# One chunk of lookahead in the attention loop of a fused transformer layer

## What was changed

The two matmuls that read a chunk's tile move into a function, and are listed one chunk later: the score matmul, exponential and mask of chunk kc+1 are listed before the reading matmuls of chunk kc. What is left in the list is flushed after the last chunk. All instructions, buffers and waits' values are otherwise built as before.

```diff
+                        pend = []
+
+                        def flush_av(kc, pb, dep_sem, dep_val):
+                            sc.wait("tensor", dep_sem, dep_val)
+                            sc.op("tensor", lambda E, pb=pb, kc=kc, hb=hb, KCg=KCg: E.matmul(
+                                psY[hb][:], V[hb][:, ts(kc, 128)], pb[:],
+                                start=(kc == 0), stop=(kc == KCg - 1)), est)
+                            av_done[kc] = sc.op("tensor", lambda E, pb=pb, kc=kc, KCg=KCg: E.matmul(
+                                psSum[:], onesc_sb[:], pb[:],
+                                start=(kc == 0), stop=(kc == KCg - 1)), est)
+
                         for kc in range(KCg):
...
                                 dep_sem, dep_val = esv, v_m
-                            sc.wait("tensor", dep_sem, dep_val)
-                            sc.op("tensor", lambda E, pb=pb, kc=kc, hb=hb, KCg=KCg: E.matmul(
-                                psY[hb][:], V[hb][:, ts(kc, 128)], pb[:],
-                                start=(kc == 0), stop=(kc == KCg - 1)), est)
-                            av_done[kc] = sc.op("tensor", lambda E, pb=pb, kc=kc, KCg=KCg: E.matmul(
-                                psSum[:], onesc_sb[:], pb[:],
-                                start=(kc == 0), stop=(kc == KCg - 1)), est)
+                            pend.append((kc, pb, dep_sem, dep_val))
+                            if len(pend) > 1:
+                                flush_av(*pend.pop(0))
+                        while pend:
+                            flush_av(*pend.pop(0))
                         av_last[h] = av_done[KCg - 1]
```

## What the kernel has to compute

```python
qkv = einsum('bte,fe->btf', layernorm(x), W_qkv)       # then rope on q and k
scores = einsum('bhqd,bhkd->bhqk', q, k) / sqrt(128)
attn = softmax(where(tril, scores, NEG_MIN), axis=-1)
x = x + einsum('bhqk,bhkd->bhqd', attn, v) @ W_proj.T
h = layernorm(x)
x = x + ((silu((h @ gate_w.T) * gate_s) * ((h @ up_w.T) * up_s)) @ down_w.T) * down_s
```

## Where the time went without the edit

| what | value |
|---|---|
| time, median of 2 runs | 9975.44 us (9921.12 to 10029.76) |
| the profiled execution's own time | 10030.5 us |
| its span (slowest core) | 10028.7 us |
| TensorE (PE) busy | 5879.5 us, 59% |
| ScalarE (ACT) busy | 1313.1 us, 13% |
| VectorE (DVE) busy | 1760.5 us, 18% |
| attention phase, from 2515 to 6610 us | 4095 us, PE busy 2227.7 us in it |
| granted TensorE clock in that phase | 0.50 of full speed |

### Profiler output for the unedited kernel

One profiled execution on the slowest core, in us unless ns is written; L12 is line 12 of the kernel. 1 busy time (PEld: TensorE's weight loads), 2 busy tenths in 40 slices (PEclk: granted clock), 3 DMA queues, 4 the chain that ended last, 5 costly groups with the idle time before them and its releaser, 6 DMA issues.

```text
span 10028.7 us, 60635 instructions; the slowest of 8 cores (9893.8 to 10028.7 us)
## 1 busy us (share of the span) xinstructions
PE 5879.5 (59%) x20864; PEld 2082.6 (21%) x20864; DVE 1760.5 (18%) x3476; ACT 1313.1 (13%) x1796; POOL 1509.8 (15%) x2622
## 2 busy tenths in 40 slices
PE   1256887842445555555555555566366666666957
PEld 1122333321000000010101011023122222322423
DVE  4433451111221111111100101113200000000001
ACT  3400000000111222222222222201100000000000
POOL 7800004489000000000000000003300000000000
PEclk9997888865555555555555555567688888888978
DMA  4443122133101001100110000023422222225676
GB/s 152 149 111 88 65 65 60 65 100 112 33 21 36 23 20 36 27 21 21 27 31 27 27 18 27 26 57 99 130 33 38 32 38 37 33 38 94 80 143 109
DMA packets 686699, 589.27 MB, mean 59 GB/s; under 512 B 543041, under 2 KB 567618, under 8 KB 668994
## 3 DMA queue, kind: packets, MB, share of 16 engines
q0 software_dynamic: 500128, 274.89, 15.9%
q1 hardware_dynamic: 61346, 226.61, 7.0%
q10 hardware_dynamic: 124928, 83.89, 3.4%
HBM read 545.35 MB, written 165.68 MB: 71 GB/s over the span
## 4 chain that ended last, share of the span: by engine, by line
PE 57%; ACT 11%; DVE 10%; DMA 8%; issue 6%; POOL 5%; SPq 2%; another core or an unknown queue 2%; ACTq 0%; DVEq 0%; POOLq 0%
PE p1ps L348 12%; ACT p2PT L482 9%; PE p2psY L493 7%; PE p2psS L476 7%; PE p4ps L688 7%; PE p2psSum L496 7%; PE p4ps L694 6%; PE p5ps L769 6%; DMA p4uw<-upC 4%; POOL s_kT L56 3%; PE p3ps L558 2%; DVE p2PT L488 2%; DVE p2SR L503 2%; SPq L56 2%
## 5 line engine op out<-in xcount | busy, mean ns | idle before, releaser
L493 PE MATMUL p2psY<-p2PT,p2V 128*128 128x512 bf16 x1280 | 749.3, 585 | 1527.3 <-DVE p2PT L488 777.8
L348 PE MATMUL p1ps<-p1W,p1lnT 128*128 128x512 bf16 x5120 | 1213.6, 405 | 351.1 <-DMA p1lnT<-s_ln1ownT 112.7
L482 ACT ACTIVATE p2PT<-p2psS,negc_sb 128x512 bf16<-128x512 f32 x1280 | 881.9, 689 | 3198.6 <-PE p2psS L476 3198.6
L688 PE MATMUL p4ps<-p4lnT,p4gw 128*128 128x512 bf16 x2816 | 766.9, 397 | 701.4 <-DMA p4uw<-upC 701.4
L476 PE MATMUL p2psS<-p2QT,p2KT 128*128 128x512 bf16 x1280 | 776.5, 607 | 83.9 <-DMA p2QT<-s_qT 68.4
L488 DVE TENSOR_TENSOR p2PT<-p2PT,p2MK 128x512 bf16<-128x512 bf16 x512 | 217.7, 425 | 3313.4 <-ACT p2PT L482 3313.4
L694 PE MATMUL p4ps<-p4lnT,p4uw 128*128 128x512 bf16 x2816 | 757.2, 393 | 0.0
L496 PE MATMUL p2psSum<-p2PT,onesc_sb 128*1 128x512 bf16 x1280 | 748.0, 584 | 0.0
L348 PEld LDWEIGHTS p1ps<-p1W,p1lnT 128*128 128x128 bf16 x5120 | 525.9, 103 | 1038.6 <-issue 681.5
L769 PE MATMUL p5ps<-p5H,p5dw 128*128 128x512 bf16 x2816 | 612.2, 381 | 130.0 <-DMA p5H<-s_h 130.0
L56 POOL DMA_DIRECT2D s_y<-p2YS x64 | 34.6, 540 | 4075.3 <-DVE p2YS L511 3535.7
(11 more groups left out here) (82 smaller groups left out, 3909.7 us busy)
## 6 DMA issues: line engine op xcount, KB each, us to landing
p5dw<-downC POOLq DMA_DIRECT2D x32, 1408.0 KB, 13.1
p0x<-x_kv SPq DMA_DIRECT2D x32, 1024.0 KB, 6.3
p1lnT<-s_ln1kvT SPq DMA_DIRECT2D x64, 512.0 KB, 13.3
p4gw<-gateC POOLq DMA_DIRECT2D x44, 512.0 KB, 6.9
p4uw<-upC POOLq DMA_DIRECT2D x44, 512.0 KB, 8.6
s_h<-p4hb POOLq DMA_DIRECT2D x44, 512.0 KB, 3.1
p5H<-s_h SPq DMA_DIRECT2D x88, 256.0 KB, 12.8
p0x<-x_own SPq DMA_DIRECT2D x16, 1024.0 KB, 6.4
```

The costliest lines, as they stand in the source:

```text
L348: v_mm = sc.op("tensor", lambda E, grp=grp, f=f, lhs=lhs, ec=ec: E.matmul(psP1[grp * 4 + f][:], lhs, W_sb[:, ec * 2048 + f * 512: ec * 204 ...
L482: v_e = sc.op("scalar", lambda E, pb=pb, sb=sb: E.activation(out=pb[:], in_=sb[:], func=AF.Exp, bias=negc0_sb[:]), ess)
L493: sc.op("tensor", lambda E, pb=pb, kc=kc, hb=hb, KCg=KCg: E.matmul(psY[hb][:], V[hb][:, ts(kc, 128)], pb[:], start=(kc == 0), stop=(kc == ...
L688: v_mm = sc.op("tensor", lambda E, gl=gl, ec=ec, t=t: E.matmul(psP4[t][:], gl, LNT[:, ec * 2048 + t * 512: ec * 2048 + (t + 1) * 512], sta ...
```

## On the chip

Faster: a run takes 20.7% less time than it did.

| what | before | after |
|---|---|---|
| time, median of all runs of the comparison | 10035.49 us (10 runs) | 8085.47 us (7894.09 to 8229.68, 12 runs) |
| ratio | 1 | 0.7926, 95% interval 0.7858 to 0.7995 |
| the profiled execution's own time | 10030.5 us | 7940.5 us |
| span of the slowest core | 10028.7 us | 7938.8 us |
| first to last score matmul | 4081.0 us | 2044.5 us |

What follows compares the result with a forecast made beforehand. It took TensorE's serial wait for exponential and mask as the bound: 1525 us from the order gave about 8450 us, 614 less about 100 from the clock gave 7940, and idle gaps made it 8000 us, range 7780 to 8470.

Steps and rivals of the forecast that it cites:

- 1527.3 us of idle time: Attention phase: TensorE's serial loop idles 1527.3 us before the first reading matmul, half for the mask, half for the exponential.
- the order alone is worth 1525 us: Attention loop at clock 0.50: hiding the wait saves 822 us on unmasked chunks plus 703 us on masked ones.
- the clock may rise: TensorE in the attention phase: with the gaps gone, the clock may rise from 0.5 to 1.00, another 614 us.
- a chunk takes about 0.96 us, masked 1.22: Attention loop at the high clock: matmuls of 0.28 us, delay about 1.35 us (masked 1.88), another 614 us saved.
- the slow start of each head: Attention phase, after each gap between heads: a slow start takes about 100 us off the 614 us clock gain.
- The gap between heads stays.: Attention phase, between heads: the change leaves TensorE's gap as it was, with no gain counted.
- The strongest way not to be faster: Attention loop: next chunk's exponential and mask queue up, round trip stays serial, about 9975 us; chances 0.02 within 2%, 0.01 slower.
- The surcharge of 60 us: Attention phase: short idle gaps cost part of the high clock, raising the forecast from 7940 to 8000 us.
- the sum itself, 7940 us: Whole kernel: 1525 us from the order, then 614 us less about 100 from the clock, leave 7940 us.

## Review

### Why the prediction was right

The prediction was 8000 us, between 7780 and 8470; the kernel took 8085.47 us in the median, 0.7926 of the time before. The main cause of the gain is the hidden wait of TensorE for the exponential and the mask. Stretches from the first to the last score matmul, by order and clock:

| | serial order | one chunk of lookahead | difference |
|---|---|---|---|
| clock 0.50, a pause of 1.32 us per chunk in both | 5744.2 us | 4052.1 us | 1692 us |
| clock 0.50, no pause | 4081.0 us (before) | no kernel stays there: the clock rises | about 1590 us, an estimate |
| clock mostly 1.00 | 3385.4 us (filler matmuls) | 2044.5 us (after) | 1341 us |

TensorE's waits in the pause kernels are for a GpSimd operation behind each chunk, put there only to keep the clock down; the filler matmuls stand in the old gap and their results go unread. Of the 2036.5 us that the stretch lost, hiding the wait is worth 1341 us when the clock is high already, two thirds of the whole. At the low clock it is worth 1692 us between the kernels with pauses; without the pause, which is also time in which exponential and mask run, about 1590 us, an estimate: a chunk took 2.62 us before, masked 3.15, and takes 1.48 or 1.55 us in the first chunks of a head after, while the clock is still at 0.50, so 768 x 1.14 + 448 x 1.60. The doubled clock is worth the rest: 696 us when the serial order gets it from filler matmuls, some 400 when the order has been changed first.

Point by point:

- **The loop is serial, and 1527.3 us of idle time stand before the first of the matmuls that read the exponential's tile.** Right: with one chunk of lookahead 228.7 us are left there.
- **At the low clock the order alone is worth 1525 us.** Right in kind and near in size, if too small: the first chunks of a head gained 1.14 us, masked 1.60 (with a pause that kept the clock at 0.50 throughout, 1.15 and 1.69), where the sum had 1.07 and 1.57. The sum took 0.515 us for every matmul; the first reading matmul now follows the score matmul after 0.38 to 0.40 us.
- **"With the gaps gone the clock may rise."** It did: 1.00 in the loop, 0.50 only around the change of heads. Filler matmuls in the old order raised it as well (0.92), and pauses in the new order kept it at 0.50, so the idle gaps had kept it down, not the order as such.
- **At the high clock a chunk takes about 0.96 us, masked 1.22.** Measured 0.99 and 1.26 us. The formula, one round trip and two more matmuls per two chunks, is the right one: with two chunks of lookahead the step fell to 0.84 us for both kinds, the pace of three matmuls in a row and of an exponential of 0.69 us with 0.16 us between two, and the kernel to 0.7582 of the time before.
- **About 100 us are lost in all to the slow start of each head.** In the head that begins at 3624.86 us the fifth score matmul starts at 3630.36 us: 5.50 us for four chunks that take 4 x 0.99 us at the high clock, 1.5 us more, 97 us over 64 heads (an estimate from one head).
- **"The gap between heads stays."** Nearly: from the last score matmul of a head to the first of the next it went from 9.57 us (3135.90 to 3145.47) to 9.01 us (3615.85 to 3624.86), and from the last reading matmul from 6.93 us (3138.54) to 6.80 (3618.06). The change leaves these gaps alone, and they are what is left to gain: 64 of 9.01 us would be 577 of the 2044.5 us, an estimate from one gap. In it TensorE waits 4.38 us for VectorE, whose reciprocal of the 512 sums of a head takes 3.34 us.
- **The strongest way not to be faster, exponentials lining up in series,** didn't come: on unmasked chunks ScalarE starts each exponential 0.16 or 0.46 us after the last one ended.
- **The surcharge of 60 us, from 7940 to 8000, for idle gaps that would lower the clock** was the step that wasn't needed: the masked chunks still leave TensorE idle (busy 6.41 of 8 us in one stretch) and the clock stays at 1.00 there.
- **That the sum itself, 7940 us, met the profiled execution of 7940.5 us is luck.** The sum started from 9975 us; the profiled execution before took 10030.5, and 50 of the 2090.0 us between the two profiled executions lie ahead of the attention phase. Within the sum two errors cancel: the order at the low clock gave about 1590 us in place of 1525, and the clock on top of it about 409 in place of 614 - 100 = 514 (768 x 0.49 + 448 x 0.29, less 97), while the gaps between heads, at nothing in the sum, gave about 36 (64 x 0.56). All three are estimates from the steps above. The mechanism was right, the exact match was not earned.

### What to carry to other kernels

Where an engine that works in order waits for the answer to its own last instruction, list the next independent instruction ahead of the wait; the idle time in front of the waiting group tells beforehand about how much there is to gain (here 1527.3 us, of which the order brought 1341 at the high clock and about 1590 at the low one). To size the new step, add the engine's own work that stands behind the wait (here the two reading matmuls) to the round trip, divide by the number of chunks in flight, and compare it with each engine's own work per chunk: where the round trip is still longer, one more chunk in flight pays again (here 0.7582 after 0.7926). Look at TensorE's granted clock too: a loop with regular idle gaps can sit at half clock throughout, and closing them then gives a second gain, here some hundreds of microseconds.

### What the runs showed of the hardware

The clock stayed at 0.50 for all of the old attention phase, 4081 us, with TensorE idle 0.98 us of every 2.62; it stayed at 1.00 through a masked stretch of the new one in which TensorE was idle 1.59 of 8 us. Matmuls whose results nobody reads raised it in the old order too (0.92 over the phase) and saved 696 us net. The Trainium skill, "TensorE: Matmul & The Clock Gate", Part 1, says that the default state is throttled and that activity releases the throttle, between the two levels of 1.2 and 2.4 GHz; the windows here agree (0.50 and 1.00; the 0.83 and 0.61 are windows in which it changed). It also says under "HAM oscillation" that waits for data between bursts of matmuls throttle the array again, burst after burst; the change of heads, where TensorE waits 4.38 us for VectorE, shows it, from 1.00 through 0.83 to 0.50 and back.

A weight load that stands behind a wait started only when the wait had ended. Timeline of the kernel before, weight load and first reading matmul of one chunk:

```profile
4201.02 0.10 PEld L493 LDWEIGHTS p2psY<-p2PT,p2V 128*128 128x128 bf16 x1 [1.46 <-issue]
4201.05 0.59 PE L493 MATMUL p2psY<-p2PT,p2V 128*128 128x512 bf16 x1 [0.99 <-ACT p2PT L482]
```

The same pair in the kernel after, at the same clock, behind a score matmul:

```profile
2475.73 0.61 PE L487 MATMUL p2psS<-p2QT,p2KT 128*128 128x512 bf16 x1
2475.74 0.11 PEld L475 LDWEIGHTS p2psY<-p2PT,p2V 128*128 128x128 bf16 x1
2476.13 0.63 PE L475 MATMUL p2psY<-p2PT,p2V 128*128 128x512 bf16 x1
...
2476.69 0.08 PEld L478 LDWEIGHTS p2psSum<-p2PT,onesc_sb 128*1 128x1 bf16 x1 [0.84 <-issue]
2476.70 0.58 PE L478 MATMUL p2psSum<-p2PT,onesc_sb 128*1 128x512 bf16 x1
```

With its data ready, the load ran under the score matmul, and the reading matmul followed after 0.40 us in place of 0.515: a low-clock chunk takes 1.48 us (3627.40 to 3628.88) where the prediction had 1.55. The Trainium skill, on the same page in Part 2, says that TensorE pulls weight loads ahead of matmuls in flight; here it did so for this load once its wait was over. It did not for the load of the sums' weights, which no wait precedes: that one starts 0.01 us ahead of its matmul. Why, no run here shows.
